# Second attention of a two-layer ViT tower: where its output is normalised, which engines mask the scores, and how the expert loader reads its table

## The edit

In the second attention q is no longer scaled. The inverse denominators, expanded and transposed as before, are copied to SBUF by ScalarE (`spread_evac`), and VectorE multiplies them into the output of the product with v (`val_norm`), which takes the place of ScalarE's copy (`val_evac`). Two of the four banks of scores are masked in another way: TensorE first adds a bf16 matrix of 0 and -3e38 to the bank, and ScalarE copies it out through a Relu. The product with v packs two heads in one output block (v is padded with zeros on the other side), so that the output projection has two chunks in place of four. The bias of that projection is added to h in the stage before (`h2_bias`). All lags of the stage are new. The logits move to another bank. The loader reads the three values of a table entry in one go, inside the loop ahead of the wait on the lane. SyncE, not GpSimd, fetches the sorted rows: the first part between the first and the second load, after all scatters have landed. The shared expert's first down projection waits for seven of the eight hidden parts.

```diff
...
-            def feed(n, lane):
-
-                def entry(at):
-                    return table[0:1, at:at + 1] if isinstance(n, int) else table[0:1, bass.ds(at, 1)]
-
-                e = sp.value_load(entry(n + T_EXPERT), min_val=0, max_val=EXPERTS - 1)
-                at = sp.value_load(entry(n + T_SLOT), min_val=0, max_val=(SLOTS - 1) * SLOT)
-                free = sp.value_load(entry(n + T_FREE), min_val=1, max_val=MAX_QUADS + 1)
+            def entry(n):
+                row = table[0:1, FEED * n:FEED * (n + 1)] if isinstance(n, int) else table[0:1, bass.ds(n * FEED, FEED)]
+                _, (e, at, free) = nc.values_load_multi_w_load_instructions(row, engines=[sp.engine], min_val=0, max_val=(SLOTS - 1) * SLOT)
+                e = nc.s_assert_within(e, 0, EXPERTS - 1, skip_runtime_bounds_check_because="the table clamps it to EXPERTS - 1")
+                return e, at, nc.s_assert_within(free, 1, MAX_QUADS + 1, skip_runtime_bounds_check_because="the table keeps it at 1 or above")
+
+            def feed(of, lane):
+                e, at, free = of
                 sp.wait_ge(s["copied_dve"], free)
                 sp.wait_ge(s["copied_act"], free)
                 sp.dma_start(feeds_s[:, bass.ds(at, SLOT)], experts1[bass.ds(e, 1)].rearrange("e p n -> (e p) n")).then_inc(lane_in[lane], 16)
 
-            for n in range(2):
-                feed(n, n)
+            def window(i):
+                q, end = (WINDOW_PARTS + (STILL,))[i:i + 2]
+                sp.dma_start(xw[:, q:end, :], sorted_x[q * 128:end * 128, :].rearrange("(r p) c -> p r c", p=128)).then_inc(windows_in[i], 16)
+
+            feed(entry(0), 0)
+            second = entry(1)
+            sp.wait_ge(xs_sent, 16 * GROUPS)
+            window(0)
+            feed(second, 1)
+            for i in range(1, len(WINDOW_PARTS)):
+                window(i)
             feeds = sp.value_load(table[0:1, T_FEEDS:T_FEEDS + 1], min_val=1, max_val=FEEDS)
             with sp.Fori(0, feeds) as r:
                 for j in range(2):
+                    of = entry(r * 2 + (j + 2))
                     sp.wait_ge(lane_in[j], 16 * (r + (SLOTS // 2 + 1)))
                     nc.sync.nop().then_inc(s["loaded"], 1)
-                    feed(r * 2 + (j + 2), j)
+                    feed(of, j)
...
             def scores(g):
+                if g == 0:
+                    pe.wait_ge(s["tri_in"], 16)
+                if g >= 1:
+                    pe.wait_ge(s["sc_ready"], 2 * g)
+                    pe.wait_ge(s["relu_ready"], 2 * g)
+                for r in range(2, 4):
+                    mm(bank(r, 4, GT)[0:GT, :, :], eye_b, never.unsqueeze(1).to_broadcast([GT, 4, GT]), start=True, stop=False)
+                pe.wait_ge(s["q1_ready"], g + 1)
                 pe.wait_ge(s["k1_ready"], 2 * (g + 1))
-                pe.wait_ge(s["qn_ready"], g + 1)
-                if g >= 1:
-                    pe.wait_ge(s["sc_ready"], 4 * g)
                 for c in range(DC):
                     for odd, k in ((0, kE), (1, kO)):
                         for r in range(4):
                             last = mm(bank(r, 4, GT)[0:GT, 2 * c + odd, :], k[32 * r:32 * r + 32, c, gcol(g)],
-                                      q1[32 * r:32 * r + 32, c, gcol(g)], start=True, stop=True, tile_position=(32 * r, 0))
+                                      q1[32 * r:32 * r + 32, c, gcol(g)], start=(r < 2), stop=(r < 2 or 2 * c + odd == 3), tile_position=(32 * r, 0))
                 last.then_inc(s["sc_done"], 1)
 
             def av(g):
-                pe.wait_ge(s["sc_ready"], 4 * (g + 1))
+                pe.wait_ge(s["sc_ready"], 2 * (g + 1))
+                pe.wait_ge(s["relu_ready"], 2 * (g + 1))
                 if g == 0:
                     pe.wait_ge(s["v1_ready"], GROUPS)
                 else:
                     pe.wait_ge(s["val_ready"], g)
-                for b in range(4):
-
-                    for r in range(4):
-                        head = 8 * (b // 2) + 2 * r + b % 2
-                        sc = S[0:GT, g % 2, (r * 4 + b) * GT:(r * 4 + b + 1) * GT]
-                        last = mm(bank(4, 4, GT)[32 * r:32 * r + 32, b, :], vpad[0:GT, g, head, :], sc, start=True, stop=True,
-                                  tile_position=(0, 32 * r))
+                for c in range(DC):
+                    for odd in range(2):
+                        for r in range(4):
+                            at = r * 4 + 2 * c + odd
+                            last = mm(bank(4, DC, GT)[32 * r:32 * r + 32, c, :], vpad[0:GT, g, 8 * c + 2 * r + odd, :],
+                                      S[0:GT, g % 2, at * GT:(at + 1) * GT], start=(odd == 0), stop=(odd == 1),
+                                      tile_position=(0, 32 * r))
                 last.then_inc(s["av_done"], 1)
...
                 pe.wait_ge(s["qz_ready"], g + 1)
                 if g >= 1:
-                    pe.wait_ge(s["qn_ready"], g)
+                    pe.wait_ge(s["spr_ready"], g)
...
-                rows(6, lambda c: valT[:, c, :], lambda c: w1o_s[:, c, :], 4).then_inc(s["wo1_done"], 1)
+                rows(6, lambda c: valT[:, c, :], lambda c: w1o_s[:, c, :], DC).then_inc(s["wo1_done"], 1)
...
-            lagged(GROUPS + 6, [(wo1, 4), (spread, 1), (av, 3), (shared_first, 5), (tr3, 5), (logits_so_far, 6), (scores, 2), (den, 0)])
+            lagged(GROUPS + 4, [(av, 1), (logits, 4), (tr3, 3), (den, 0), (scores, 0), (wo1, 1), (spread, 0), (shared_first, 2)])
...
             def shared_down(g):
-                if g == 0:
-                    pe.wait_ge(s["hid_ready"], 2 * IC)
+                if g % (GROUPS // 2) == 0:
+                    pe.wait_ge(s["hid_ready"], 2 * IC - 1 if g == 0 else 2 * IC)
...
-            def val_evac(g):
-                act.wait_ge(s["av_done"], g + 1)
-                if g >= 1:
-                    act.wait_ge(s["wo1_done"], g)
-                A(valT[:, :, :].rearrange("p a t -> p (a t)"), bank(4, HALF), ACT.Copy).then_inc(s["val_ready"], 1)
+            def spread_evac(g):
+                act.wait_ge(s["spread_done"], g + 1)
+                if g >= 1:
+                    act.wait_ge(s["val_ready"], g)
+                A(spr, P[5][:, 32:32 + DC * GT].rearrange("p (c t) -> p c t", c=DC), ACT.Copy).then_inc(s["spr_ready"], 1)
+
+            def relu_scores(g):
+                act.wait_ge(s["sc_done"], g + 1)
+                if g == 1:
+                    act.wait_ge(s["blank_in"], 32)
+                if g >= 2:
+                    act.wait_ge(s["av_done"], g - 1)
+                for r in range(2, 4):
+                    A(S[0:GT, g % 2, r * 4 * GT:(r + 1) * 4 * GT], P[r][0:GT, 0:4 * GT], ACT.Relu).then_inc(s["relu_ready"], 1)
...
-            lagged(GROUPS + 5, [(expand, 1), (lambda g: g + 1 < GROUPS and exp1(g + 1), 0), (k_evac, 1), (val_evac, 3), (x3_evac, 5)])
+            lagged(GROUPS + 3, [(spread_evac, 1), (k_evac, 0), (x3_evac, 3), (lambda g: g + 1 < GROUPS and exp1(g + 1), 0), (relu_scores, 0), (expand, 0)])
...
+            def h2_bias(g):
+                dve.wait_ge(s["x2_ready"], g + 1)
+                V.tensor_tensor(h[:, g, :], h[:, g, :], bo1_s[0:GT, :], ALU.add).then_inc(s["h_biased"], 1)
...
-            def norm_q(g):
-                dve.wait_ge(s["spread_done"], g + 1)
-                V.tensor_tensor(q1[:, :, gcol(g)], q1[:, :, gcol(g)], P[5][:, 32:32 + DC * GT].rearrange("p (c t) -> p c t", c=DC), ALU.mult)\
-                    .then_inc(s["qn_ready"], 1)
+            def val_norm(g):
+                dve.wait_ge(s["av_done"], g + 1)
+                dve.wait_ge(s["spr_ready"], g + 1)
+                if g >= 1:
+                    dve.wait_ge(s["wo1_done"], g)
+                V.tensor_tensor(valT, bank(4, DC, GT), spr, ALU.mult).then_inc(s["val_ready"], 1)
...
-                for r in range(4):
+                for r in range(2):
...
             def h3_moments(g):
                 dve.wait_ge(s["wo1_done"], g + 1)
-                link(V.tensor_tensor(xr[:, 0, :], P[6][0:GT, 0:D], bo1_s[0:GT, :], ALU.add))
-                V.tensor_tensor(h[:, g, :], h[:, g, :], xr[:, 0, :], ALU.add).then_inc(s["h0_ready"], 1)
+                dve.wait_ge(s["h_biased"], g + 1)
+                V.tensor_tensor(h[:, g, :], h[:, g, :], P[6][0:GT, 0:D], ALU.add).then_inc(s["h0_ready"], 1)
...
-            lagged(GROUPS + 4, [(mask_scores, 3), (inverse, 1), (h3_moments, 4), (norm_q, 1), (elu1, 0), (x3_scale, 4)])
-
...
-            for g in range(GROUPS):
-                pool.wait_ge(xs_sent[g], 16)
+                    .then_inc(xs_sent, 16)
...
-            for i, q in enumerate(WINDOW_PARTS):
-                end = (WINDOW_PARTS + (STILL,))[i + 1]
-                pool.dma_start(xw[:, q:end, :], sorted_x[q * 128:end * 128, :].rearrange("(r p) c -> p r c", p=128)).then_inc(windows_in[i], 16)
...
```

More of the change, by code:

```diff
@@ L53 @@
 BV0, BO0, NXB, BV1, BO1 = range(5)
-T_EXPERT, T_SLOT, T_FREE, T_QUAD = 0, EXPERTS, 2 * EXPERTS, 3 * EXPERTS
+FEED = 3
+T_QUAD = FEED * EXPERTS
```

(62 more changed lines are left out.)

## The computation

```python
q = elu(x @ Wq + bq) + 1;  k = elu(x @ Wk + bk) + 1;  v = x @ Wv + bv   # 16 heads of 16
s = s + einsum('bhd,bhm->bhdm', k_i, v_i)        # scan over the 26 positions
z = z + k_i
value = einsum('bhd,bhdm->bhm', q_i, s) / (einsum('bhd,bhd->bh', q_i, z) + 1e-6)
out = values @ Wo + bo
# routed experts
order = argsort(topk_ids); sorted_x = (x * sigmoid(topk_val))[order]
y = ragged_dot(silu(ragged_dot(sorted_x, gate)) * ragged_dot(sorted_x, up), down)
```

## Baseline

| | value |
|---|---|
| median of 3 runs | 376.33 us (371.1 to 379.56) |
| the profiled execution, its own time | 375.38 us |
| its span | 373.7 us |
| mean granted TensorE clock | 0.931 |
| TensorE matmul busy | 307.7 us, 82% |
| VectorE busy | 214.4 us, 57% |
| ScalarE busy | 128.6 us, 34% |
| GpSimd busy | 55.8 us, 15% |
| chain that ended last | PE 59%, DVE 19%, DMA 11%, issue 4%, ACT 3% |

### Its profile

How to read it: one execution, slowest core, us unless ns; L and a number is a source line. 1 busy time by engine, 2 the same in 40 slices (tenths; PEclk the granted TensorE clock), 3 DMA queues, 4 the chain that set the end, 5 groups by cost and what they waited for, 6 DMA issues and landing times.

```text
span 373.7 us, 6931 instructions
## 1 busy us (share of the span) xinstructions
PE 307.7 (82%) x2500; PEld 220.7 (59%) x2500; DVE 214.4 (57%) x605; ACT 128.6 (34%) x293; POOL 55.8 (15%) x76
## 2 busy tenths in 40 slices
PE   2996979389899999999837777999889999924776
PEld 1774558289799999999615555675443555311231
DVE  0453763333465566553466999847748866705635
ACT  1111233232324223332324252219146555605532
POOL 0121000110111111010000010111731311241132
PEclk9998989779999999999975999999999999975898
DMA  8999980005336414417771000000389887899231
GB/s 297 411 422 428 392 252 2 0 1 209 98 146 225 156 74 166 169 45 296 293 308 75 2 2 3 7 2 2 85 322 345 323 320 271 322 323 342 83 43 16
DMA packets 12443, 67.95 MB, mean 182 GB/s; under 512 B 1842, under 2 KB 6426, under 8 KB 8314
## 3 DMA queue, kind: packets, MB, share of 16 engines
q1 hardware_dynamic: 10106, 63.58, 45.1%
q0 software_dynamic: 2304, 3.94, 4.5%
HBM read 61.60 MB, written 5.91 MB: 181 GB/s over the span
## 4 chain that ended last, share of the span: by engine, by line
PE 59%; DVE 19%; DMA 11%; issue 4%; ACT 3%; SPq 1%; DVEq 1%; POOL 1%; ACTq 0%; POOLq 0%
PE P L327 16%; DMA arena<-experts_dram 9%; PE P L435 8%; PE P L447 8%; PE P L614 6%; DVE arena L1040 4%; PE P L361 4%; PE P L471 3%; PE P L564 3%; PE P L423 2%; DMA arena<-patches_dram 1%; PE P L627 1%; DVE arena L972 1%; DVE arena L1013 1%; DVE st L893 1%
## 5 line engine op out<-in xcount | busy, mean ns | idle before, releaser
L327 PE MATMUL P<-arena 128*104 128x256 f32 x320 | 80.7, 394 | 10.7 <-DMA arena<-patches_dram 7.0
L327 PEld LDWEIGHTS P<-arena 128*104 128x104 f32 x320 | 52.8, 176 | 24.9 <-issue 7.7
L1258 POOL TENSOR_TENSOR rstd<-var,mhalf 104x1 f32<-104x1 f32 x40 | 21.9, 548 | 227.4 <-DVE var L895 227.4
L614 PE MATMUL P<-arena,cols 128*32 128x512 f32 x288 | 37.9, 674 | 16.6 <-ACT cols L825 14.6
L800 ACT ACTIVATE arena<-arena 128x1024 f32 x31 | 31.5, 1050 | 26.8 <-SPq L312 13.1
L614 PEld LDWEIGHTS P<-arena,cols 128*32 128x32 f32 x288 | 9.3, 121 | 38.9 <-issue 20.6
L447 PE MATMUL P<-arena 128*128 128x104 f32 x256 | 29.9, 275 | 2.4 <-ACT arena L749 2.4
L435 PEld LDWEIGHTS P<-arena 128*128 128x128 f32 x256 | 30.8, 197 | 1.3 <-issue 0.7
L447 PEld LDWEIGHTS P<-arena 128*128 128x128 f32 x256 | 29.7, 192 | 3.1 <-issue 1.4
L435 PE MATMUL P<-arena 128*128 128x104 f32 x256 | 30.7, 280 | 0.5 <-issue 0.5
L749 ACT ACTIVATE arena<-P,arena 128x104 f32<-128x104 f32 x64 | 17.0, 348 | 28.8 <-PE P L435 28.8
(11 more groups left out here) (198 smaller groups left out, 467.5 us busy)
## 6 DMA issues: line engine op xcount, KB each, us to landing
arena<-experts_dram SPq DMA_DIRECT2D x22, 1536.0 KB, 8.4
arena<-experts_dram SPq DMA_DIRECT2D x8, 2048.0 KB, 12.3
arena<-patches_dram SPq DMA_DIRECT2D x4, 624.0 KB, 6.4
sorted_x<-arena SPq DMA_DIRECT2D x1, 2056.0 KB, 35.4
arena<-shared_dram SPq DMA_DIRECT2D x1, 1536.0 KB, 32.5
arena<-w_dram SPq DMA_DIRECT2D x1, 1024.0 KB, 9.9
out_dram<-arena SPq DMA_DIRECT2D x1, 1024.0 KB, 33.5
out_dram<-h POOLq DMA_DIRECT2D x8, 104.0 KB, 6.9
```

What stands on the lines that cost most here:

```text
L327: last = mm(P[b][0:a.shape[1], col:col + D], a, rhs(c), start=(c == 0), stop=(c == chunks - 1))
L614: last = mm(P[b][part, :], xT[:, c, part], weights(u)[:, c * INNER:(c + 1) * INNER], start=(c == 0), stop=(c == DC - 1), tile_position=(0, ...
L1258: nc.gpsimd.tensor_tensor(rstd[:, :], var[:, :], mhalf[:, :], ALU.pow).then_inc(s["rstd_ready"], 1)
```

## Timing with the edit

New time over old: 0.9423, so faster.

The changed kernel takes 353.33 us (median of 10 runs, 350.04 to 355.46); the kernel before took 376.23 us beside it (10 runs, 371.1 to 380.05). The ratio is 0.9423, with a 95% interval of 0.9363 to 0.9483: 5.8% faster. Ratios leave out executions more than 1.5% above the fastest of their own kernel; medians and ranges count every one. The profiled execution took 352.1 us, its span is 350.4 us (373.7 before).

A forecast was written before the change was run, and what follows sets the result against it. VectorE was taken to bound the kernel where the change acts; 376.3 us less 8 (intervals), 5 (start of stage), 2 (end of stage) and 3 (loads) gave 358 us, 8 in 10 between 351 and 366.

The forecast's parts named there:

- a round trip through TensorE and ScalarE: Second attention: scores to normalisation enters every interval, which stays at 6.2 us; with the second load delayed, 374 us total.
- the seven intervals: Between the second attention's eight groups: each interval falls from 6.0 to about 4.8 us, giving back 8 us.
- the way out: Second attention, end of last masking to last logits: from 9.4 to an estimated 7 us, 2 us less.
- the loads: Last third: reading the entry ahead of the wait takes perhaps 1 us off each of four gaps, 3 us counted.
- way in: Second attention, first scan to first masking: from 9.8 to about 4.5 us, 5 us less, as scores need only q and k.
- The delay of the second load: Loader: the second load now waits for the scatters, which may cost a microsecond of the gain in the gaps.
- An early start: After the second attention: routing tables, and with them the expert loads and loop over blocks, start about 15 us earlier.

The follow-up runs named there:

- the two later series: Follow-up runs beside the kernel before: four experiments beside one of 373.88 us, then the changed kernel again and short lags with q normalised beside one of 378.11 us.

## Afterwards

### Why the prediction was right

The measured 353.3 us lie inside the range of 351 to 366 us, 4.7 us under the forecast 358. The mechanism was right in the main: VectorE bounded the stage, and taking work off it shortened the stage. But the path that the forecast named as its danger, a round trip through TensorE and ScalarE, did come last in the changed kernel, at a price that it could bear. Three terms of the sum were mis-sized: the seven intervals and the way out were put too high, the loads too low.

**The main cause.** The second attention became 12.5 us shorter from its first scan to the loader's table (78.1 to 65.6 us; 65.5 in a second profile of the changed kernel). With this half of the change alone the stage took 65.4 us. The forecast gave this stage 15 us. Three steps lead through the 12.5: shorter lags in the old order gave 1.7 us (76.4), which is within what the old attention differs by between two profiles (78.1 and 79.8); normalising the output, with the bias out of the stage, the packed product with v and the lags that this allows, 5.6 us more (70.8); and taking half of the masks off VectorE the last 5.2 us (65.6). The place of the normalisation is what makes a short way in possible: with q scaled first, the first masking came 6.8 us after the first scan even with short lags, with the output scaled 2.7 to 4.1 us. The output scaled with the old long lags was not run.

**The interval between groups.** The forecast was 8 us over seven intervals: 1.5 us less per group from two maskings and a bias addition off VectorE, and 0.3 us of new waits. In the middle of the stage, at a granted clock of 1.00, the interval fell from 6.23 to 5.03 us, just the 1.2 us of the forecast, and VectorE's busy time per group from 5.99 to 4.73 us. With all masks put back on VectorE it was 5.78 us, with VectorE busy for 5.57. So before, VectorE set the interval. In the changed kernel the ring of scores, Relu, expansion, transposes and product with v sets it at 5.03 us, with TensorE busy for 4.72 us and VectorE for 4.73. This is the round trip that the forecast feared, only that it does not hold the interval at 6.2 us. The Relu copies and mask matmuls, which took the place of half of the maskings, lie on it with 0.93 and 0.39 us. Over all seven intervals, from the start of the first group's masking to that of the last, 5.4 us were gained (42.0 us before; 36.6 us, from 189.99 to 226.58, in the changed kernel) and not 8. The first interval was hardly shorter, 6.8 before and 6.7 us, both at half the clock. The last two of before were short already, 5.5 and 4.7 us, where VectorE had no more scans to do, while the ring still took 5.03 us. The last group's own maskings gave 0.9 us more, for which the forecast had no term.

A masking's own duration is no part of the miss. The Trainium skill ("VectorE: DVE Perf Modes", the section on the TRN2 errata) gives 120 cycles and one per element for an operation out of PSUM, an estimate of 558 ns for 416 elements at 0.96 GHz; the trace has 581 to 586 ns, and the trace decides.

**Way in and way out.** The forecast was 5 us from the first scan to the first masking, and 2 us from the last masking to the last logits. Measured: 5.7 us (9.8 to 4.1; 6.7 in the second profile of the changed kernel) and 0.5 us (9.4 to 8.9). The way out hardly shrank. One block of the shared expert's matmuls (2.98 us, started at 232.11) stands ahead of the last two groups' logits in TensorE's program, as it did before; that this is the reason was not tested.

**The loads.** This is the term that was too small: 3 us forecast, with a microsecond of loss. From the table to the end it was 7.3 us (106.2 to 98.9), 8.3 us in the second profile. The forecast took 1 us off each of four gaps between a landing and the next issue. The gap fell by 2.0 us (2.27 to 0.30), and the gain came over the whole loop of loads, not only at its end: the 14 loads took 63.3 us from first to last issue in place of 69.8. With the three values read late again, 4.8 us of the 7.3 came back (ratio 0.9574 instead of 0.9423). The rest is left for fetching the rows on SyncE and the earlier down projection, but it is hardly more than two profiles of one kernel differ by. The delay of the second load, feared to cost something, did not show as a loss: the loader's half alone shortened all behind the table by 8.5 us.

**An early start is kept.** The forecast passed the whole gain of the attention on to the end, though transfers set the pace of the last third. That held: with the loader unchanged and the attention alone shorter, the time from table to end was 105.1 us against 106.2. The first load is issued 3.7 to 4.0 us behind the table in every profile, and so the loads shift with it.

**What was luck.** The sum came close because its errors partly cancel: the stage gave 2.5 us less than forecast, the loads 4.3 us more. Of the 23.3 us between the first two profiles 3.5 us lie ahead of the attention, and the second profile of the changed kernel does not have them (first scan at 190.4 us against 185.9). There 12.6 us of the attention and 8.3 us behind it remain, 19.9 us net of the 1 us lost in front, close to the 18 us that the sum gave. The rest of the 22.9 us between the medians is not pinned to an instruction. The mean granted clock may have a part in it, which is not shown: it was 0.924 to 0.936 in all runs of the kernel before in the two later series, and 0.942 in all runs of the changed kernel in the second of them. Also, the execution profiled for the kernel before, 375.4 us, is faster than that kernel's median of 378.1 us there.

### What to carry to other kernels

Work that a later linear step can do on its output (here the division by the denominator) need not stand ahead of the product; moved behind it, and with the lags shortened to match, the pipeline starts a step earlier. Where one engine is busy nearly all the time of a group, count its operations per group and move whole ones to engines that wait; the interval shrinks by that work until the next path comes last, here a ring through TensorE and ScalarE at 5.03 us. The moved work can lie on that path itself, so work out its length before moving more. The gain counts in the full intervals, and less in the first and last ones. In a loader, read everything that the next transfer needs before the wait for the last one: 2.0 us of address reading behind a landing cost this kernel 4.8 us in all.

### What the runs showed of the hardware

Three single reads of a table entry into SyncE's registers cost 2.0 us between a landing and the next issue (2.27 us before, 0.30 us in the changed kernel), twice what was assumed.

TensorE's granted clock differs between executions of the same code. Between 34.4 and 69.8 us of the changed kernel's first profile, and in the same stretch of its second, the windows view shows:

```profile
34.40:69.80 35.40, 27.37 (x120) 18.56 (x120) 20.28 (x48) 10.52 (x23) 1.10 (x2) 0.93 0.56 200
```

```profile
35.50:72.90 37.40, 29.30 (x120) 19.86 (x120) 20.28 (x48) 10.51 (x23) 1.10 (x2) 0.88 0.50 175
```

The same 120 matmuls at a mean granted clock of 0.93 and of 0.88: 1.9 us more busy time and a stretch that is 2.0 us longer. The Trainium skill ("TensorE: Matmul & The Clock Gate", "What's actually happening") says that the number of matmuls at 1.2 GHz varies from run to run of one kernel; this pair of profiles agrees. A stage's difference should therefore be measured from an instruction in front of it, not from the start of the kernel.

VectorE operations that follow one another overlap in the record: four maskings of 0.58 us each take 2.08 us in all, so one more costs 0.50 us.

With all masks on VectorE, TensorE's mean clock over the masking stretch was 0.77 (0.90 in the changed kernel). The first three intervals between groups took 6.4 us each (192.7 to 211.8 us), and those at a clock of 1.00 took 5.78 us.
